# A gate on the last 21 loads: each is issued only when the load three places ahead has landed

## The chip, the cores and the metric

The kernel runs as one program on the 8 cores of one Trainium2 chip. Cores 0 to 3 form one die, cores 4 to 7 the other. Every core computes its own 1250 of the 10000 output rows and exchanges nothing with the others. The metric is the device time in microseconds of the slowest core, so one late core sets it. The engines are called PE (matrix multiplication; PEld is its weight load), ACT (scalar engine), DVE (vector engine) and SP (here it only issues transfers). A transfer is spread over 16 DMA engines, and each of them raises the transfer's semaphore by one when its share is in place; a wait for 16 is a wait for the last of them.

## The reference

```python
h0 = maximum(layernorm(x), 0)                    # 10000 x 128
h  = item_feat @ W_item.T + b_item               # 10000 x 128
b  = h0 @ W_user.T + b_user
out = x + relu(adj @ h + b)                      # adj is 10000 x 10000, float32
```

Nearly all of the bytes are adj: a core reads its 1250 rows, transposed, as 50 MB. Each float32 operand of the large product is split into a rounded high part and a low remainder, and three products are summed: high by high, low weights by high, high weights by low.

## The kernel before

**Tiles and pieces.** The 10000 items (the contraction) are cut into 78 tiles of 128 and a tail of 16. Tiles 0 to 71 are one piece each, 128 by 1250 elements (640,000 bytes). The last six tiles are cut by output bank, so that the three banks end one after the other: pieces 72 to 74 are bank 0 (two tiles by 512 columns, 1024 columns each), pieces 75 to 77 are bank 1 (the same size), pieces 78, 79 and 80 are bank 2 (678, 452 and 226 columns). That makes 81 pieces.

**Loads.** `LOADS` (line 50) says how the pieces are fetched: 2 loads of one piece, 29 of two pieces each (pieces 2 to 59), then 21 of one piece each (pieces 60 to 80). So loads 31 to 42 fetch pieces 60 to 71, and loads 43 to 51 fetch pieces 72 to 80. All go through `load_pieces` (line 282), issued by SP, in order. A load waits until the 12-piece ring `a_ring` has room: `low_done` counts pieces that DVE is through with, and a load whose last piece is i needs i - 11 of them. SP also issues the item blocks (`load_items`, line 276, one for each six tiles) between the loads; the last, for group 12, stands behind load 32. After load 51 SP issues the three stores of the result (line 303).

**One piece on the engines.** ACT waits for the piece's load to have landed (line 312 and following) and writes the high part into `high_ring` (line 318, 8 pieces). DVE subtracts and writes the low part into `low_ring` (line 392, 6 pieces). PE multiplies (line 476): 3 products with the high part of h, 3 with its low part, 3 for the low part of the piece (2, 2 and 2 for a piece of one bank and two tiles). Each group of six tiles also needs its h: 12 recorded matmuls on PE (line 469, group 12 just ahead of piece 63), an addition and a subtraction on DVE (lines 377 and 384) and a copy on ACT (line 311).

**The end.** `finish_bank` (line 396) adds x and the relu on DVE. Bank 0 is finished between the low parts of pieces 75 and 76; banks 1 and 2 after the last low part. PE multiplies the low parts of pieces 78 to 80 last. The order on each engine is written out in the code; nothing is scheduled at run time.

Of the kernel before, what the change touches and what calls it, by code (L numbers as in the profile page):

```python
# [25 lines left out]
TILES = N_ITEM // P  # L26
# [23 lines left out]
LOADS = [(t,) for t in range(2)] + [(t, t + 1) for t in range(2, TILES - 18, 2)]  # L50
# [5 lines left out]
A_UNITS, HIGH_UNITS, LOW_UNITS = 12, 8, 6  # L56
# [71 lines left out]
def load_cols(load):  # L128
    return sum(piece_cols(PIECES[i]) for i in LOADS[load])
# [5 lines left out]
def pieces_before(i, units):  # L135

    return max(i + 1 - units, 0)


def raw_at(i):  # L140

    first = LOADS[LOAD_OF[i]][0]
    return first % A_UNITS * UNIT + sum(piece_cols(PIECES[k]) for k in range(first, i))
# [22 lines left out]
def build(nc, adj_blocks, adj_tail, x_rows, item_groups, first_cols, later_cols, out):  # L166
    ctx = ExitStack()
    with ctx:
# [3 lines left out]
        def sem(name):  # L172
            return ctx.enter_context(nc.semaphore(name))
# [40 lines left out]
        a_in = [sem(f"a_in{s}") for s in range(A_UNITS)]  # L214
# [44 lines left out]
        def group(tensor, slots, g):  # L259

            at = g % slots * GROUP_COLS
            return tensor[:, at:at + GROUP_SIZES[g] * HID]
# [11 lines left out]
        @block.sync  # L274
        def _(sp):
            def load_items(g):
                if g > ITEM_SLOTS:
                    sp.wait_ge(h_multiplied, g - ITEM_SLOTS + 1)
                sp.dma_start(group(item_ring, ITEM_SLOTS, g),  # L279
                             item_groups[g * P:(g + 1) * P, :]).then_inc(item_in[g % ITEM_SLOTS], 16)  # L280

            def load_pieces(load):
                pieces, cols = LOADS[load], load_cols(load)
                if pieces_before(pieces[-1], A_UNITS):
                    sp.wait_ge(low_done, pieces_before(pieces[-1], A_UNITS))
                source = adj_blocks[BLOCK_AT[load]:BLOCK_AT[load + 1]].rearrange("(p c) -> p c", p=P)[:, 0:cols]
                at = raw_at(pieces[0])
                sp.dma_start(a_ring[:, at:at + cols], source).then_inc(a_in[load % A_UNITS], 16)  # L288

            sp.dma_start(first[:, :], first_cols).then_inc(first_in, 16)  # L290
            sp.dma_start(xr[:, :], x_rows).then_inc(x_in, 16)
            sp.dma_start(later[:, :], later_cols).then_inc(later_in, 16)
            for load, pieces in enumerate(LOADS):
                for g in range(1, GROUPS):
                    if LOAD_BEFORE[g] in pieces:
                        load_items(g)
                load_pieces(load)
                if TAIL_LOAD in pieces:
                    sp.dma_start(tail_raw[:, :], adj_tail).then_inc(tail_in, 16)
            for b in range(BANKS):  # L300
                sp.wait_ge(bank_finished, b + 1)
                cols = slice(BANK_AT[b], BANK_AT[b] + WIDTHS[b])
                sp.dma_start(out[:, cols], xo[:, cols]).then_inc(out_stored, 16)
            sp.wait_ge(out_stored, BANKS * 16)

        @block.scalar
        def _(act):
# [6 lines left out]
            def high_piece(i):  # L314
                act.wait_ge(a_in[LOAD_OF[i] % A_UNITS], (LOAD_OF[i] // A_UNITS + 1) * 16)
                if pieces_before(i, HIGH_UNITS):
                    act.wait_ge(piece_used, pieces_before(i, HIGH_UNITS))
                nc.scalar.activation(ring(high_ring, HIGH_UNITS, i), raw(i),  # L318
                                     ACT.Copy).then_inc(high_done, 1)
# [289 lines left out]
```

## Time and profile before

| | us |
|---|---|
| median of 3 runs (lowest to highest) | 183.85 (182.95 to 183.95) |
| the profiled execution, its own time | 183.32 |
| its span, slowest core (core 0) | 181.6 |
| spans of the 8 cores | 179.4 to 181.6 |
| PE busy on core 0 | 171.6 (95%) |
| DVE busy | 141.0 (78%) |
| ACT busy | 115.6 (64%) |
| DMA: data moved, mean rate | 56.95 MB, 314 GB/s |

The time of an execution is the slowest core's span and 1.7 us around it (183.32 less 181.6). The busy share of an engine is an average over the whole span; what bounds a stretch is read from the waits in that stretch. In the windows below, the DMA column is the mean busy share of the 16 DMA engines and can read a little above 1, since a packet counts for the window in which it started.

### The profile page before, as it was taken

Reading aid. Unit: us, or ns where it says so; the run is one execution under the profiler, and the core shown is the slowest. Engines: PE = TensorE matmul, PEld = TensorE weight load, DVE = VectorE, ACT = ScalarE, POOL = GpSimd, SP = SyncE. Lnnn points to the kernel's source line nnn. Section 1 sums busy time; section 2 is a strip of 40 time slices with the busy share of each in tenths; the row PEclk is TensorE's granted clock in tenths of the full one; section 3 lists DMA queues with packets and bytes.
Section 4 is the critical chain, followed back from the end, with each engine's and each line's share of the span. In section 5 each row is a group of like instructions: output and inputs, shape, how many; then the busy total and the mean of one; then the engine's idle time right before and its main releaser. Section 6 shows DMA issues by size and latency. Waiting matters only on the chain.

```text
span 181.6 us, 2411 instructions; the slowest of 8 cores (179.4 to 181.6 us)
## 1 busy us (share of the span) xinstructions
PE 171.6 (95%) x896; PEld 142.0 (78%) x896; DVE 141.0 (78%) x138; ACT 115.6 (64%) x117; POOL 0.2 (0%) x4
## 2 busy tenths in 40 slices
PE   6767999999999999999999999999999999999993
PEld 4556888687777788888888888887878888888663
DVE  2079199677799959959797897796877979888693
ACT  3055479956998965736765565566766756857560
POOL 0000000000000000000000000000000000000000
DMA  4999999999999999999999999999999999999622
GB/s 125 263 304 339 359 321 349 328 349 342 342 324 343 353 324 344 353 332 335 310 330 350 330 344 347 335 331 346 338 333 338 337 323 341 338 338 328 219 81 83
DMA packets 10123, 56.95 MB, mean 314 GB/s; under 512 B 1136, under 2 KB 1520, under 8 KB 6400
## 3 DMA queue, kind: packets, MB, share of 16 engines
q1 hardware_dynamic: 10112, 56.81, 93.5%
q8 instruction: 7, 0.11, 0.3%
q14 instruction: 4, 0.03, 0.1%
HBM read 56.16 MB, written 0.64 MB: 313 GB/s over the span
## 4 chain that ended last, share of the span: by engine, by line
DMA 54%; PE 13%; DVE 11%; ACT 10%; issue 7%; SPq 2%; DVEq 0%; ACTq 0%
DMA a_ring<-adj_blocks 54%; PE sums L476 10%; DVE low_ring L392 9%; ACT high_ring L318 8%; ACT xr L366 2%; PE h_ps L469 1%; PE sums L545 1%; DVE h_sum L377 1%; SPq L288 1%; ACT tail_moving L343 1%; PE aux L506 1%; DVE tail_moving L446 1%; SPq L279 1%; ACT h_high L311 0%; DVE xo L401 0%
## 5 line engine op out<-in xcount | busy, mean ns | idle before, releaser
L392 DVE TENSOR_TENSOR low_ring<-a_ring,high_ring 128x1250 fp32r<-128x1250 f32 (+3 forms) x81 | 111.8, 1409 | 24.7 <-ACT high_ring L318 24.4
L318 ACT ACTIVATE high_ring<-a_ring 128x1250 fp32r<-128x1250 f32 (+3 forms) x81 | 94.7, 1205 | 45.2 <-DMA a_ring<-adj_blocks 45.2
L476 PE MATMUL sums<-high_ring,h_high 128*128 128x512 f32 (+1 forms) x234 | 61.1, 368 | 2.8 <-ACT high_ring L318 2.6
L476 PE MATMUL sums<-low_ring,h_high 128*128 128x512 f32 (+1 forms) x234 | 59.6, 362 | 0.8 <-DVE low_ring L392 0.6
L476 PE MATMUL sums<-high_ring,h_low 128*128 128x512 f32 (+1 forms) x234 | 59.2, 360 | 0.0
L476 PEld LDWEIGHTS sums<-high_ring,h_high 128*128 128x128 f32 x234 | 38.9, 193 | 11.3 <-issue 5.4
L476 PEld LDWEIGHTS sums<-low_ring,h_high 128*128 128x128 f32 x234 | 38.4, 191 | 11.5 <-DVE low_ring L392 5.1
L476 PEld LDWEIGHTS sums<-high_ring,h_low 128*128 128x128 f32 x234 | 39.0, 193 | 7.2
L469 PE MATMUL h_ps<-first,item_ring 128*128 128x128 f32 x144 | 18.1, 275 | 0.0
L469 PEld LDWEIGHTS h_ps<-first,item_ring 128*128 128x128 f32 x144 | 17.0, 192 | 0.5
L377 DVE TENSOR_TENSOR h_sum<-h_ps,first 128x768 f32<-128x768 f32 x13 | 12.4, 952 | 3.7 <-PE h_ps L469 3.6
L384 DVE TENSOR_TENSOR h_low<-h_sum,h_high 128x768 fp32r<-128x768 f32 x13 | 12.4, 953 | 0.4 <-ACT h_high L311 0.4
L311 ACT ACTIVATE h_high<-h_sum 128x768 fp32r<-128x768 f32 x13 | 10.8, 831 | 1.3 <-DVE h_sum L377 1.3
L413 DVE BATCH_NORM_STATS2 stats<-xr 128x6 f32<-128x128 f32 x10 | 2.1, 281 | 6.8 <-DMA xr<-x_rows 6.8
L327 ACT ACTIVATE xo<-sums 128x512 f32<-128x512 f32 (+1 forms) x3 | 1.5, 524 | 8.9 <-PE sums L506 8.9
L512 PE MATMUL aux<-tail_moving 128*128 128x512 f32 x7 | 3.4, 652 | 1.5 <-DVE tail_moving L407 1.5
L366 ACT ACTIVATE xr<-xr,shift,rstd 128x128 f32<-128x128 f32 x10 | 4.1, 478 | 0.0
L469 PEld LDWEIGHTS h_ps<-first 128*128 128x128 f32 x12 | 2.6, 329 | 1.8 <-DMA first<-first_cols 1.8
L469 PE MATMUL h_ps<-first 128*128 128x128 f32 x12 | 2.9, 434 | 1.1 <-DMA first<-first_cols 1.1
L358 ACT ACTIVATE user_t<-aux 128x512 f32<-128x512 f32 (+1 forms) x3 | 1.6, 529 | 3.4 <-PE aux L506 3.4
L512 PEld LDWEIGHTS aux<-tail_moving 128*128 128x128 f32 x7 | 2.1, 324 | 2.0 <-DVE tail_moving L407 1.5
L506 PE MATMUL sums<-later,xr 128*128 128x128 f32 x10 | 2.4, 424 | 0.9 <-DMA later<-later_cols 0.9
(29 smaller groups left out, 22.9 us busy)
## 6 DMA issues: line engine op xcount, KB each, us to landing
a_ring<-adj_blocks SPq DMA_DIRECT2D x29, 1250.0 KB, 20.2
a_ring<-adj_blocks SPq DMA_DIRECT2D x14, 625.0 KB, 20.5
item_ring<-item_groups SPq DMA_DIRECT2D x12, 384.0 KB, 21.4
a_ring<-adj_blocks SPq DMA_DIRECT2D x6, 512.0 KB, 19.6
xr<-x_rows SPq DMA_DIRECT2D x1, 640.0 KB, 7.8
first<-first_cols SPq DMA_DIRECT2D x1, 512.0 KB, 5.2
out<-xo SPq DMA_DIRECT2D x2, 256.0 KB, 2.2
a_ring<-adj_blocks SPq DMA_DIRECT2D x1, 339.0 KB, 17.6
```

Of the source, the lines that this page charges most:

```text
L279: sp.dma_start(group(item_ring, ITEM_SLOTS, g), item_groups[g * P:(g + 1) * P, :]).then_inc(item_in[g % ITEM_SLOTS], 16)
L311: nc.scalar.activation(group(h_high, H_SLOTS, g), group(h_sum, SUM_SLOTS, g), ACT.Copy).then_inc(h_high_done, 1)
L318: nc.scalar.activation(ring(high_ring, HIGH_UNITS, i), raw(i), ACT.Copy).then_inc(high_done, 1)
L366: last = nc.scalar.activation(rows, rows, ACT.Relu, bias=shift[:, g:g + 1], scale=rstd[:, g:g + 1])
L377: nc.vector.tensor_tensor(group(h_sum, SUM_SLOTS, g).rearrange("p (t h) -> p t h", t=n), h_ps[g % 2][:, 0:n * HID].rearrange("p (t h) -> p ...
L384: nc.vector.tensor_tensor(group(h_low, H_SLOTS, g), group(h_sum, SUM_SLOTS, g), group(h_high, H_SLOTS, g).bitcast(F32), ALU.subtract).then ...
L392: nc.vector.tensor_tensor(ring(low_ring, LOW_UNITS, i), raw(i), ring(high_ring, HIGH_UNITS, i).bitcast(F32), ALU.subtract).then_inc(low_do ...
L413: last = nc.vector.bn_stats(stats[:, g, :], xr[:, g * HID:(g + 1) * HID])
L469: last = nc.tensor.matmul(h_ps[g % 2][:, cols], items[:, cols], w_item, start=True, stop=True)
L476: return nc.tensor.matmul(sums[b][:, 0:WIDTHS[b]], weights[:, at:at + HID], moving[:, lo:hi], start=start, stop=stop)
L506: last = nc.tensor.transpose(to[:, k * P:(k + 1) * P], xr[:, g * HID:(g + 1) * HID], ident)
L512: nc.tensor.matmul(aux[:, 0:WIDTHS[0]], tail_moving[:, 0:P], tail_moving[:, 0:WIDTHS[0]], start=True, stop=True)
```

## The change

Loads 31 to 51 (the pieces 60 to 80) get one more wait. Load n now also waits until load n - 3 has landed with all its 16 engines. Load 31 waits for load 28, which is one of the double loads. The function `load_pieces` is otherwise the same, and the wait for room in the ring stays.

```diff
+def loads_ahead(load):
+
+    return 3 if LOADS[load][0] >= TILES - 18 else 0
+
+
 def raw_at(i):
@@
                 if pieces_before(pieces[-1], A_UNITS):
                     sp.wait_ge(low_done, pieces_before(pieces[-1], A_UNITS))
+                ahead = loads_ahead(load)
+                if ahead:
+                    sp.wait_ge(a_in[(load - ahead) % A_UNITS], ((load - ahead) // A_UNITS + 1) * 16)
                 source = adj_blocks[BLOCK_AT[load]:BLOCK_AT[load + 1]].rearrange("(p c) -> p c", p=P)[:, 0:cols]
```

No instruction changes its place. What SP has in its queue around the first gated loads, before (a row is one transfer or several alike, with the semaphores that it waits for; 128x1250 is a load of one piece, 128x2500 of two):

```order
L288 DMA a_ring<-adj_blocks 128x2500 [waits low_done] x2
L288 DMA a_ring<-adj_blocks 128x1250 [waits low_done] x2
L279 DMA item_ring<-item_groups 128x768 [waits h_multiplied]
L288 DMA a_ring<-adj_blocks 128x1250 [waits low_done] x10
L288 DMA a_ring<-adj_blocks 128x1024 [waits low_done] x6
```

and the same place now:

```order
L296 DMA a_ring<-adj_blocks 128x2500 [waits low_done] x2
L296 DMA a_ring<-adj_blocks 128x1250 [waits a_in4,low_done]
L296 DMA a_ring<-adj_blocks 128x1250 [waits a_in5,low_done]
L284 DMA item_ring<-item_groups 128x768 [waits h_multiplied]
L296 DMA a_ring<-adj_blocks 128x1250 [waits a_in6,low_done]
L296 DMA a_ring<-adj_blocks 128x1250 [waits a_in7,low_done]
```

The rows are the same transfers in the same order; every single load has gained a wait on the semaphore of the load three places ahead (`a_in4` is load 28's, as 28 modulo 12 is 4). The item block of group 12 has no gate of its own but stands behind a gated load. At the end of SP's queue, before:

```order
L288 DMA a_ring<-adj_blocks 128x678 [waits low_done]
L288 DMA a_ring<-adj_blocks 128x452 [waits low_done]
L288 DMA a_ring<-adj_blocks 128x226 [waits low_done]
L303 DMA out<-xo 128x512 [waits bank_finished] x2
L303 DMA out<-xo 128x226 [waits bank_finished]
```

and now:

```order
L296 DMA a_ring<-adj_blocks 128x678 [waits a_in10,low_done]
L296 DMA a_ring<-adj_blocks 128x452 [waits a_in11,low_done]
L296 DMA a_ring<-adj_blocks 128x226 [waits a_in0,low_done]
L311 DMA out<-xo 128x512 [waits bank_finished] x2
L311 DMA out<-xo 128x226 [waits bank_finished]
```

The three stores stand behind the last gated load, whose gate is load 48 (`a_in0`).

## Rows read from the trace of the kernel before

**Rows 1.** Spans and mean granted clocks of the cores.
```profile
core 0: 181.6 us, clock 1.000
...
core 3: 180.2 us, clock 0.991
...
core 5: 181.4 us, clock 1.000
```

**Rows 2.** Chain that ended last, core 0: start us, us, what.
```profile
151.19 19.38 DMA a_ring<-adj_blocks
...
170.59 1.07 ACT high_ring L318
...
173.43 1.23 DVE low_ring L392
...
174.70 4.13 PE sums L476 x26
```

**Rows 3.** ACT's timeline, core 0: start us, us, instruction, idle before it.
```profile
142.77 1.25 ACT L318 ACTIVATE high_ring<-a_ring 128x1250 fp32r<-128x1250 f32 x1 [0.43 <-DMA a_ring<-adj_blocks]
...
148.41 1.25 ACT L318 ACTIVATE high_ring<-a_ring 128x1250 fp32r<-128x1250 f32 x1 [1.30 <-DMA a_ring<-adj_blocks]
...
163.25 1.25 ACT L318 ACTIVATE high_ring<-a_ring 128x1250 fp32r<-128x1250 f32 x1 [0.40 <-DMA a_ring<-adj_blocks]
...
173.37 2.47 ACT L318 ACTIVATE high_ring<-a_ring 128x1024 fp32r<-128x1024 f32 x4 [0.20 <-DMA a_ring<-adj_blocks]
```

**Rows 4.** PE's timeline, core 0, same columns.
```profile
144.84 0.74 PE L476 MATMUL sums<-high_ring,h_high 128*128 128x512 f32 x3
...
150.03 1.51 PE L469 MATMUL h_ps<-first,item_ring 128*128 128x128 f32 x12
151.29 0.82 PE L476 MATMUL sums<-high_ring,h_high 128*128 128x512 f32 x3
...
165.19 0.75 PE L476 MATMUL sums<-high_ring,h_high 128*128 128x512 f32 x3
...
177.77 0.27 PE L476 MATMUL sums<-high_ring,h_high 128*128 128x226 f32 x1
```

**Rows 5.** PE's timeline, core 3: item product of group 12.
```profile
150.08 1.51 PE L469 MATMUL h_ps<-first,item_ring 128*128 128x128 f32 x12
```

**Rows 6.** PE's timeline, core 5: item product of group 12.
```profile
150.99 1.51 PE L469 MATMUL h_ps<-first,item_ring 128*128 128x128 f32 x12
```

**Rows 7.** Stretches, core 3: length, busy by engine, granted clock, DMA share, GB/s.
```profile
core 3: us, PE busy (x) PEld busy (x) DVE busy (x) ACT busy (x) POOL busy (x), PEclk, DMA share, GB/s
...
150.00:158.00 8.00, 8.00 (x48) 6.98 (x47) 7.04 (x6) 5.62 (x5) 0.00 (x0) 1.00 1.00 332
...
170.00:176.00 6.00, 6.00 (x31) 4.99 (x30) 5.87 (x8) 3.54 (x5) 0.00 (x0) 1.00 0.26 98
```

**Rows 8.** Stretches, core 0, same columns.
```profile
160.00:166.00 6.00, 6.00 (x33) 5.08 (x32) 5.15 (x4) 4.46 (x4) 0.00 (x0) 1.00 1.00 329
...
169.00:170.00 1.00, 1.00 (x5) 0.57 (x4) 0.28 (x1) 0.69 (x1) 0.00 (x0) 1.00 0.83 258
170.00:171.00 1.00, 0.99 (x4) 0.47 (x4) 0.94 (x1) 0.41 (x1) 0.00 (x0) 1.00 0.63 225
171.00:172.00 1.00, 0.94 (x3) 0.53 (x4) 0.31 (x1) 0.65 (x1) 0.00 (x0) 1.00 0.31 118
...
173.00:174.00 1.00, 1.00 (x4) 0.83 (x5) 1.00 (x2) 0.80 (x2) 0.00 (x0) 1.00 0.13 51
```

**Rows 9.** Transfers by kind, core 0: issuer, count, KB each, us to landing.
```profile
a_ring<-adj_blocks SPq DMA_DIRECT2D x14, 625.0 KB, 20.5
...
a_ring<-adj_blocks SPq DMA_DIRECT2D x6, 512.0 KB, 19.6
...
first<-first_cols SPq DMA_DIRECT2D x1, 512.0 KB, 5.2
out<-xo SPq DMA_DIRECT2D x2, 256.0 KB, 2.2
```

**Rows 10.** SP's waits, core 0: total us, times, longest us.
```profile
SPq L288 <- DVE low_ring L392: 127.7, 45, 8.5
```

## The prediction

> **What bounds the kernel now.** I read the spans of the cores first, since only the slowest counts: core 0 has 181.6 us and core 5 is 0.2 behind it [rows 1]. The profiled execution took 183.32 us, which is 1.7 more than core 0's span; the median of the runs shown is 183.85. The sum below is made against 183.32.
>
> Then the chain that ended last on core 0. The reader is to see a landing at 170.57 (151.19 + 19.38), a copy on ACT, DVE's low part at 173.43 and then 26 matmuls back to back [rows 2]. The landing is load 46 (piece 75): the timeline of ACT has the copies of pieces 61, 63, 71 and then 77 to 80 at 142.77, 148.41, 163.25 and 173.37, each right behind a landing [rows 3], and the copy at 170.59 is two ahead of the one at 173.37. So by the chain the kernel waits for memory up to the end.
>
> The timeline of PE says something else of the same stretch. Piece 60, the first gated one, is multiplied from 144.84, the item product of group 12 at 150.03, piece 63 from 151.29, piece 71 from 165.19 [rows 4]. From 151.29 to 165.19 are eight pieces, so 1.74 us each; on core 3 PE is busy for all of each stretch, at the same granted clock of 1.00 [rows 7], and does the same work no faster. PE is running behind its inputs: piece 61 was copied by 144.02 and used one piece after 144.84, at 146.57 (2.5 us later), piece 63 was copied by 149.66 and used at 151.29 (1.6 us later), piece 71 was copied by 164.50 and used at 165.19 (0.7 us later) [rows 3, 4]. Only in the last pieces has that store of work gone, and PE busy reads 0.99 and 0.94 of a microsecond between 170 and 172 [rows 8].
>
> **How much an earlier landing can give.** Core 3 shows PE without gaps: from its item product of group 12 at 150.08 to its end at 180.2 are 30.1 us [rows 1, 5]. That is the floor from this point, for no engine's work is changed. Core 0 starts the same product at 150.03, so its floor is 180.1, 1.5 below what it took. Core 5 starts it at 150.99, so its floor is 181.1, only 0.3 below its 181.4 [rows 1, 6]. When the product is reached is set by pieces up to 62, and PE has been behind its inputs since before piece 60; the gate cannot move that. The slowest core can therefore come down from 181.6 to 181.1 and no further: at most 0.5 us, whatever the gate does for memory.
>
> **The change part by part.** It removes and moves nothing. It adds 21 waits, on SP, which today waits for DVE on these loads anyway (127.7 us over 45 waits) [rows 10]. The wait's own cost on SP is nothing: SP issues one load in about 1.8 us and has no other work.
>
> *What the gate holds back.* A load of 625 KB takes 20.5 us from issue to landing, one of 512 KB takes 19.6 [rows 9]. At 329 GB/s [rows 8] 640,000 bytes need 1.9 us and 524,288 bytes 1.6 us, so ten or more loads stand in the queue. With the gate there are three. The wait always comes into force, as three loads are some 5.7 us and the ring allows 20.
>
> *Does the slowest DMA engine run dry?* Load n is issued when n - 3 has landed, and then n - 2 and n - 1 are still to come: 3.8 us of work (3.1 for the small loads). Against it stands the round trip from issue to landing without the moving of bytes. No load of before was issued into an empty queue beside a busy memory, so I bound it. The stores of 256 KB take 2.2 us [rows 9]; less 0.8 for 262,144 bytes at 329 GB/s that is 1.4. The first transfer of the program takes 5.2 us for 512 KB [rows 9]; less 1.6 that is 3.6, the other end. Three loads cannot take less than the round trip and one load's bytes. With 1.4: (1.4 + 1.6) / 3 = 1.0 us a load, below 1.6, no cost. With 3.6: (3.6 + 1.6) / 3 = 1.73 against 1.6, so 0.13 each over loads 43 to 46, 0.5 us, and nothing for the 625 KB loads, (3.6 + 1.9) / 3 = 1.83 against 1.9. I take the near end, 1.4, since the stores are issued into a queue that the kernel has already warmed. Term: 0, ends 0 and +0.5.
>
> The Trainium skill, DMA: Bandwidth & Descriptors, section Latency and other measured facts, gives HBM access 0.2 us on average and 2 us at high load, and calls it the main part of a transfer's fixed cost of about 2 us. By that rule the fixed cost beside eight loading cores would be some 3.8 us, an estimate from the page, and the small loads would come to 1.8 us each, about +0.8 us up to load 46; the store's 2.2 us in all does not show such a cost, but it ran when memory was quiet.
>
> *What it does to the leading DMA engines.* The 16 engines are not level. From 169 on some are through with the whole queue (DMA share 0.83, then 0.63, 0.31), while loads 46 to 48 land only from 170.6 to 173.4 [rows 2, 3, 8]. So the first engine is some 4 to 5 us ahead of the last. Behind the gate an engine can be ahead by at most three load times less the round trip and its own load: with 1.4 for the first and the load at 381 GB/s (the pace of the few in 171 to 172, below) for the second, 4.7 - 1.4 - 1.4 = 1.9 us on small loads and 5.7 - 1.4 - 1.7 = 2.6 on large ones. The leading engines will idle. Does that speed up the lagging ones? The rows at the end answer in part: rate by share is 329 GB/s at share 1.00, 225 / 0.63 = 357 at 0.63, 118 / 0.31 = 381 at 0.31 [rows 8]. With 37% of the engines idle the rest run 8% faster. So memory is shared only a little; mostly an engine's pace is its own. If 10 to 15% idle, the lagging ones gain about 2 to 3% over the some 30 us between the landings of load 31 (about 141) and load 46, 0.6 to 0.9 us of earlier landing. Against that an engine that is ahead can no longer save up for a slow spell; the lead taken away is 4.5 - 2.3 = 2.2 us, and none to all of it may be paid. Value taken: the two cancel, 0. Ends for the landing: -0.9 and +2.2.
>
> *From landing to end.* On core 0 a later landing of load 46 costs its full size, an earlier one gives up to 1.5; on core 5 it gives 0.3. For the slowest core: ends -0.5 and +2.2 (+2.7 with the round trip's end added).
>
> *The last loads and the stores.* Load 51 is now issued when load 48 lands, 173.4 [rows 3]. With 1.4 and 0.35 for its 116,000 bytes it is there at 175.1, and PE wants piece 80 at 177.77 [rows 4]: hidden. With 3.6 it is there at 177.3, and copy and subtraction would bring it some 0.3 us too late. Term 0, ends 0 and +0.3. The store of bank 0 stands behind it on SP; DVE ends bank 0 just ahead of the low part at 173.43 [rows 2], so it is issued at about 173.5 either way and has until 181 to land. The item block of group 12 goes out with load 32 and keeps its place in the queue between loads 32 and 33, hence its landing.
>
> **Sum.** 0 (waits) + 0 (round trip) + 0 (levelled engines) + 0 (last loads) = no change: 183.3 by the profiled execution; the runs' median is 0.5 above it, and I set 183.6 between the two.
>
> **Rivals.**
> *The engines level out and landings come earlier.* For: the DMA engines stand at share 0.13 to 0.83 in the last microseconds while PE has gaps; the pace of the rest rises a little. Against: PE's own floor on core 5. Time: 183.32 - 0.5 = 182.8. Chance 0.20, and since it ends at the 0.5% bound against the median, about half of it would read as faster.
> *The gate costs throughput (slower).* One engine after another has a slow spell, at the gated loads 31 to 48 with the small ones the worst, and the lead that covered it is gone; what is late next is ACT's copy of pieces 74 to 77 and PE behind it, which has no store of work left there. It decides from a landing of load 46 later than 171, as each 0.1 us then goes to the end in full. Half of the lead lost is +1.1, with the round trip's end +0.5: 183.32 + 1.6 = 184.9. For: the pace of an engine is mostly its own. Against: the slowest engine always has two loads in its queue. Chance 0.24.
> *The gate does nothing, since the wait is already fulfilled.* Against: 20 us to landing and the ring's ten loads. It would also give no change. Chance 0.02.
> The forecast has 0.54.
>
> **How the numbers follow.** 0.5% is 0.9 us, about what a measurement of this kernel can tell from no change. Faster: 0.10 of the first rival and 0.03 from the forecast, 0.13. Slower: 0.22 of the second and 0.03 of the forecast, 0.25. Within: 0.62. Range: from 182.6 (the floor 182.8 and a little of the runs' spread) to 185.1 (the slower case at 184.9, and half of what lies above it left out).
>
> **What would show it.** Right: issue to landing of the 625 KB loads falls from 20 to about 6 us; the DMA share between 145 and 168 is somewhat under 1 and falls off more steeply after 170; core 0's load 46 lands within 0.5 us of 170.6; the item product of group 12 still starts at about 150 to 151; PE's waits in the last 10 us stay near 1 us. The levelling is shown by the landing of load 46 before 170 with PE without gaps up to the end. The cost is shown by idle time of ACT on the gated loads that grows from piece to piece, with PE waiting for the high or low part ahead of piece 74. The prediction is wrong if the round trip of a gated load exceeds 3.6 us, or if the share falls and the rate does not hold at 320 GB/s.

## The result: 1.3% slower

The changed kernel takes 186.17 us (median of 6 runs, 185.43 to 186.66) against 183.72 us (182.95 to 184.35, 6 runs) before. The ratio is 1.0129, 95% interval 1.0094 to 1.0164: slower, by about 2.4 us. I had forecast no change, 183.6 us with a range of 182.6 to 185.1; the case I gave a quarter, the gate that costs throughput, came about, and with a larger size than its 184.9.

In the profiled execution (186.25 us) every core is slower than in the one of before. The spans of the cores after, as in [rows 1]:

```profile
core 0: 182.5 us, clock 0.991
core 1: 183.6 us, clock 0.990
core 2: 183.0 us, clock 0.991
core 3: 181.3 us, clock 0.989
core 4: 184.5 us, clock 0.981
core 5: 184.0 us, clock 0.991
...
```

The transfers by kind, page of the slowest core after (core 4), which answer to [rows 9]:

```profile
a_ring<-adj_blocks SPq DMA_DIRECT2D x14, 625.0 KB, 6.8
...
a_ring<-adj_blocks SPq DMA_DIRECT2D x6, 512.0 KB, 6.6
```

The gate does what it says: issue to landing falls from 20 to under 7 us. SP's waits on core 4 (total us, times, longest) show what now holds the loads back (L293 is the gate, L296 the wait for room in the ring); before there was one such row of 45 waits for DVE [rows 10]:

```profile
SPq L296 <- DVE low_ring L400: 95.3, 26, 7.7
SPq L293 <- DMA a_ring<-adj_blocks: 50.3, 21, 11.0
```

The chain that ended last on core 4 (start us, us, what) now steps from landing to gate to landing, in every third load up to load 44:

```profile
148.99 6.03 DMA a_ring<-adj_blocks
155.02 0.02 issue
155.04 0.02 SPq L293
155.06 0.03 issue
155.09 6.08 DMA a_ring<-adj_blocks
161.17 0.02 issue
161.19 0.02 SPq L293
161.21 0.39 issue
161.59 7.57 DMA a_ring<-adj_blocks
169.16 0.02 issue
169.18 1.07 ACT high_ring L326
170.25 0.14 issue
170.38 1.16 PE sums L484 x4
...
171.55 10.23 PE sums L484 x44
```

The gate's own time is 0.02 us, and for most loads 0.05 us with the issue; the cost is that each link of this chain, one set of three loads, takes 6.0 to 7.6 us, where three 625 KB loads need 5.7 at memory's pace and three 512 KB loads 4.7. The longest, 7.6 us, is load 44 (piece 73): 15 of its 16 engines had landed within 5.4 us of its issue, the last one 2.2 us later, and loads 45 and 46 show the same (15 engines by 5.6 and 5.3 us, the last by 7.2 and 6.9).

Stretches of core 4 after (length, busy us by engine, granted clock, DMA share, GB/s):

```profile
145.00:150.00 5.00, 5.00 (x32) 4.38 (x32) 3.54 (x3) 2.30 (x2) 0.00 (x0) 1.00 0.85 241
150.00:155.00 5.00, 5.00 (x30) 4.29 (x29) 4.78 (x5) 2.70 (x3) 0.00 (x0) 1.00 1.01 334
155.00:160.00 5.00, 5.00 (x28) 4.18 (x26) 4.19 (x4) 3.93 (x4) 0.00 (x0) 1.00 0.88 273
160.00:165.00 5.00, 5.00 (x25) 3.80 (x24) 3.50 (x4) 3.26 (x4) 0.00 (x0) 1.00 0.99 294
...
168.00:170.00 2.00, 0.19 (x1) 0.00 (x0) 0.00 (x0) 0.82 (x1) 0.00 (x0) 1.00 0.48 193
170.00:172.00 2.00, 1.61 (x5) 1.12 (x6) 1.72 (x2) 1.62 (x3) 0.00 (x0) 0.86 0.87 248
172.00:174.00 2.00, 2.00 (x6) 1.52 (x6) 1.96 (x2) 1.61 (x2) 0.00 (x0) 0.50 0.82 236
174.00:176.00 2.00, 2.00 (x9) 1.58 (x8) 0.79 (x2) 0.18 (x1) 0.00 (x0) 0.79 0.88 225
176.00:178.00 2.00, 2.00 (x10) 1.43 (x9) 1.28 (x2) 1.34 (x2) 0.00 (x0) 1.00 0.46 143
```

Two of the same stretches on core 4 before:

```profile
145.00:150.00 5.00, 5.00 (x32) 4.38 (x31) 4.18 (x4) 2.57 (x3) 0.00 (x0) 1.00 1.00 326
...
155.00:160.00 5.00, 4.99 (x27) 3.97 (x26) 4.43 (x4) 4.71 (x5) 0.00 (x0) 1.00 1.01 358
```

The reader is to see two things. The rate falls to 241, 273 and 294 GB/s, with one stretch of 334 between them, although the DMA engines still read 0.85 and more busy. Over all 8 cores from 145 to 165 the share is 0.95 and the rate 295 GB/s, where they were 1.00 and 335. The busy share counts the time that packets took, and packets took longer: 256 ns for one of 5000 bytes from 145 to 160, mean of all cores, against 235 before. And PE has 0.19 us of work between 168 and 170; before, its idle time from the item product of group 12 to the end was at most 0.28 us on any core.

From the landing records (the time at which each of the 16 engines raises a load's semaphore), averaged over the 8 cores of the profiled execution, in us from each core's start; the spread is from the first engine to the last, at load 46:

| | load 42 lands | load 46 | load 48 | spread | slowest span |
|---|---|---|---|---|---|
| before | 162.9 | 169.6 | 172.3 | 5.6 | 181.6 |
| after | 163.5 | 171.1 | 175.2 | 1.9 | 184.5 |

Load 42 is 0.7 us late, load 46 1.4 us, load 48 2.9 us; the slowest span of this execution grew by 2.9 us too, the median time by 2.4. The item product of group 12 starts at 149.4 on average, as before (149.5), so the whole loss lies behind it.

### The profile page after: what moved, and what is told of

Same layout as the page of the kernel before. It is cut to its first block, busy times and chain, and to the rows that moved or that the text cites. A ratio compares the mean times of both kernels' runs of the same rounds, so it can differ in the third digit from the quotient of the medians.

```text
span 184.5 us, 2432 instructions; the slowest of 8 cores (181.3 to 184.5 us)
## 1 busy us (share of the span) xinstructions
PE 171.2 (93%) x896; PEld 141.2 (77%) x896; DVE 140.9 (76%) x138; ACT 115.7 (63%) x117; POOL 0.2 (0%) x4
## 4 chain that ended last, share of the span: by engine, by line
DMA 66%; PE 11%; DVE 7%; issue 6%; ACT 6%; SPq 4%; ACTq 0%; DVEq 0%
DMA a_ring<-adj_blocks 66%; PE sums L484 10%; DVE low_ring L400 5%; ACT high_ring L326 5%; SPq L296 2%; SPq L284 1%; PE h_ps L477 1%; DVE tail_moving L454 1%; DVE h_sum L385 1%; ACT h_high L319 0%; ACT tail_moving L351 0%; PE aux L514 0%; DVE h_low L392 0%; SPq L300 0%; SPq L299 0%
## 5 line engine op out<-in xcount | busy, mean ns | idle before, releaser
L484 PE MATMUL sums<-low_ring,h_high 128*128 128x512 f32 (+1 forms) x234 | 60.7, 367 | 1.1 <-DVE low_ring L400 1.0
L409 DVE SCALAR_TENSOR_TENSOR xo<-sums,xo 128x512 f32<-128x512 f32 (+1 forms) x3 | 1.8, 590 | 1.7 <-PE sums L484 1.7
```

The lines of the kernel that those rows point to most:

```text
L484: return nc.tensor.matmul(sums[b][:, 0:WIDTHS[b]], weights[:, at:at + HID], moving[:, lo:hi], start=start, stop=stop)
```

## The experiments

Theory A: with a gate k places back, k loads share one time from issue to last landing, and if that time is longer than memory's for k loads, the difference is lost in each turn of the loop. Rival B: a gate costs by the lead that it takes from the leading engines, judged by the spread of the landings. Rival C: the waits themselves, or SP's longer code. Ratios are against the kernel before on the same chip at the same time; medians of different chips and times are not compared, since that kernel's own median lay between 183.4 and 186.6 us. Where no more is said, the edit is to the changed kernel's function.

**How far back, first four and six.**

```diff
-    return 3 if LOADS[load][0] >= TILES - 18 else 0
+    return 4 if LOADS[load][0] >= TILES - 18 else 0     # gate4; 6 in gate6
```

> The gate looks four loads back instead of three. Theory A (loop): with the gate a set of k loads takes one time from issue to last landing, and on the small loads of the changed kernel that time is about 5.7 us, so three loads give 1.9 us each where memory gives one in 1.6. With four in the loop 5.7 to 6.3 us give 1.4 to 1.6 each: nearly the whole cost goes, 183.7 to 184.5. Rival B (lost lead: any gate that holds the leading engines back costs in proportion to the lead it takes): four back still takes a good part of the 4 to 5 us lead, about half of the cost stays, 184.8 to 185.2. Rival C (the extra waits themselves, or SP's longer code): as with three back, 186.2.

> The gate looks six loads back. Theory A (loop): 6 loads need 9.4 us at memory's pace, far above one issue to landing, so no cost: 183.3 to 184.1. Rival B (lost lead): the lead allowed is about 6 us, more than the engines have, no cost either. Rival C (the waits themselves): 186.2. If levelling helps at all, it would show here as up to 0.5 us below the kernel before, 183.2.

gate4: ratio 0.996 (0.9934 to 0.9986). gate6: 0.9995 (0.9964 to 1.0026). C falls: 21 waits are the same 21 waits. B as I had put it falls too: four back takes nearly the whole lead (spread at load 46 1.9 us, as with three back) and costs nothing; it gains. The gain has its own place. In gate4 load 46 lands on average at 168.2 and load 48 at 171.2, 1.5 and 1.1 us earlier than before. Part of that is the execution (this one was the fastest of its eight); counted from the item product of group 12, load 48 lands after 22.8 us before and after 21.9 in gate4. Core 6, the slowest of gate4 at 180.1 us, in stretches:

```profile
155.00:160.00 5.00, 5.00 (x28) 4.24 (x27) 4.27 (x4) 3.55 (x4) 0.00 (x0) 1.00 0.98 323
160.00:165.00 5.00, 5.00 (x28) 4.21 (x28) 4.12 (x3) 3.74 (x4) 0.00 (x0) 1.00 1.06 336
...
170.00:172.00 2.00, 2.00 (x10) 1.65 (x9) 1.87 (x3) 1.35 (x2) 0.00 (x0) 1.00 0.95 313
```

The rate stays above 310 GB/s, between 170 and 172 as well, where core 0 of before had 225 and 118, with a third and then two thirds of its engines already through [rows 8]; and PE has no gap. The chain that ended last in gate4 is PE's own:

```profile
149.75 1.34 PE h_ps L477 x12
151.10 25.91 PE sums L484 x135
```

That is the first rival of the prediction: the engines level, the landings come earlier, and PE's floor stops the gain. gate6 lands load 48 at 171.8, with a spread of 3.7 us at load 46.

**Which loads.**

```diff
-    return 3 if LOADS[load][0] >= TILES - 18 else 0
+    return 3 if LOADS[load][0] >= TILES - END_TILES else 0                  # small_only: loads 43 to 51
+    return 3 if TILES - 18 <= LOADS[load][0] < TILES - END_TILES else 0     # big_only: loads 31 to 42
```

> Gate three back on loads 43 to 51 only, the pieces cut by bank. In the changed kernel's profile load 42 lands on average 0.7 us later than before, load 48 2.9 us later, so most of the delay arises on the small loads. Theory A (loop): the small loads are those for which three in flight are too few, so most of the cost stays, 185.4 to 186.2. Rival (the cost builds up evenly over the 18 single loads as lead is lost): a third to a half of it, 184.6 to 184.9.

> Gate three back on loads 31 to 42 only; loads 43 to 51 are free again. Theory A (loop): three loads of 625 KB take 6.3 us or so from issue to landing against 5.7 us at memory's pace; once the engines' lead is used up this costs 0.2 us a load, about 0.7 us at load 42, of which PE's store of work hides most on the cores that have one: 183.7 to 184.5. Rival (even build-up): 185.2 to 185.6.

small_only: 1.011 (1.0079 to 1.0141). big_only: 1.0078 (1.0054 to 1.0102). The small loads alone bring most of the cost, as A has it. For big_only the ratio, which is 1.4 us, lies above A's estimate and below the even build-up: I had thought that PE's store of work would hide more. On average load 42 lands 0.5 us later than before and load 48, at 173.0, 0.7 us. The cost sits on the slowest core: core 5 has 1.4 us of gaps on PE behind its item product and ends at 183.2, while the mean of the other seven is 180.9 against 180.5 before. The two costs add up to more than the whole (1.9% against 1.3%). Each of the two kernels pays once for bringing the engines level and for PE's store of work, which the change pays once in all; that reading is argued, not tested, and each of the two rests on four runs.

**The loop by itself.** One and two back.

```diff
-    return 3 if LOADS[load][0] >= TILES - 18 else 0
+    return 1 if LOADS[load][0] >= TILES - END_TILES else 0     # gate1_small
+    return 2 if LOADS[load][0] >= TILES - 18 else 0            # gate2
```

> Gate one back, on loads 43 to 51 only: each of them is issued into an empty queue while the other cores load too. This measures the round trip by itself. In the changed kernel load 51 (113 KB, the queue nearly empty) took 2.35 us from issue to its last engine. Theory A (loop: round trip, bytes and spread add up): that plus about 1.1 to 1.3 us for the rest of 512 KB, 3.4 to 3.6 us a load, so load 48 lands near 184 and the time is 194 to 197. Rival (the round trip of 3.6 us that the first transfer of the program shows): 3.6 + 1.6 = 5.2 us a load, load 48 near 194, time 205 or more. Rival B (only the lead matters): at most the 5 us of lead are lost, below 189.

> Gate two back on loads 31 to 51. Theory A: two loads share one issue-to-landing of some 5.2 to 5.6 us (2.0 round trip, 1.3 to 1.7 own bytes, about 2 spread), 2.6 to 2.8 us a load against 1.6 and 1.9; over 18 loads 15 us more, less 3 us of work in the queue at the start: 192 to 199. Rival B (lost lead alone): not more than the whole lead of 5 us, below 189.

gate1_small: 201.9 us (one run, so without an interval; its spans are 195.2 to 200.2). gate2: 197.1 us (one run), inside the 192 to 199 of theory A. Both lie far above the 189 that rival B allows. Transfers by kind, gate1_small, then gate2:

```profile
a_ring<-adj_blocks SPq DMA_DIRECT2D x6, 512.0 KB, 3.6
...
a_ring<-adj_blocks SPq DMA_DIRECT2D x1, 339.0 KB, 2.8
```

```profile
a_ring<-adj_blocks SPq DMA_DIRECT2D x14, 625.0 KB, 5.6
...
a_ring<-adj_blocks SPq DMA_DIRECT2D x6, 512.0 KB, 4.4
```

gate1_small measures the disputed cost in part: a 512 KB load issued into an empty queue takes 3.6 us on the slowest core, 2.0 more than its bytes at memory's pace. So the round trip is 2.0 us there, between my two ends of 1.4 and 3.6. But all cores are gated at once, and core 6 moves only 126 GB/s from 163 to 196 instead of some 330; the round trip beside a memory at full pace is not measured by it. The Trainium skill, DMA: Bandwidth & Descriptors, section Latency and other measured facts, has a fixed cost of about 2 us, which agrees. It calls memory access, 2 us at high load, the main part of that cost. My 3.8 added it on top; no run here shows whether anything comes on top at full load.

The time itself, 201.9, missed my 194 to 197. Load 48 lands at 184.0 on average, where I had put it, but loads 49 to 51, gated too, take 8.1 us more, and core 6 lands its last at 195.0. Core 6 had one load of 4.1 us, and PE after its gaps is granted 0.91 of full speed over the stretch from 163 to 196 instead of 1.00.

Over all cores, loads 43 to 48, from the landing records:

| gate | issue to first engine's landing | issue to last landing | a load | memory's time for the set (1.57 each) | lost in a turn |
|---|---|---|---|---|---|
| 1 back | 2.9 | 3.5 | 3.5 | 1.6 | 1.9 |
| 2 back | 3.4 | 4.6 | 2.3 | 3.1 | 1.5 |
| 3 back (the change) | 3.8 | 5.6 | 1.9 | 4.7 | 0.9 |
| 4 back | 4.5 | 6.4 | 1.6 | 6.3 | 0.1 |

This table is the finding. If a round trip of 2.0 us were simply hidden behind the loads already in the queue, two back would hide it but for 0.3 us (3.5 - 1.6 = 1.9 us against one load's 1.6), and three back entirely. Instead the further loads in flight take only 0.4, 0.6 and 0.8 us off the loss. The first engine lands later with each, and the spread to the last grows from 0.6 to 1.2, 1.8 and 2.0 us.

Where in the loop the time goes is only in part shown. With the gate 3 back a load is issued on average 1.8 us before the first engine is through with the load ahead of it, and 3.7 us before the last; 2 back it is 1.0 and 2.3, 4 back 2.8 and 4.9. Against a round trip of 2.0 us the first engines run dry two back and, by a little, three back, and none does four back; that fits. The last engine is not dry on average even three back, so its lateness needs something more: a longer round trip at full load, or slow spells of single engines like the one at load 44 on core 4. Each load in flight covers more of both, and no run here separates them.

**What the fastest tail could give.** The kernel before, without gate, loads 43 to 51 cut to 64 columns each; the kernel leaves out the rest of their data.

```diff
+                if load >= 43:
+                    source, cols = source[:, 0:64], 64
                 sp.dma_start(a_ring[:, at:at + cols], source).then_inc(a_in[load % A_UNITS], 16)
```

> The kernel before, without gate, but loads 43 to 51 fetch only 64 of their columns, so the last pieces land as if memory were free (the rest of their data is left out). It measures what the fastest possible landing of the tail can give. Theory (PE's floor): the spans end 30.1 us after the item product of group 12 on every core, slowest core about 181, time 182.5 to 183.2. Rival (memory bounds the end, as the chain of waits reads): several microseconds less, below 181.

tail_tiny: 0.9969 (0.9938 to 1.0000), 182.9 us. The tail, 3.8 MB of a core's 57, is cut to 0.3 MB and lands by 164 instead of 174, and the kernel gains 0.3%. Three of its spans:

```profile
core 1: 178.5 us, clock 0.990
...
core 5: 180.8 us, clock 0.972
core 6: 178.6 us, clock 0.990
```

On cores 1, 5 and 6 the item product of group 12 starts at 148.5, 150.8 and 148.7, so they end 30.0, 30.0 and 29.9 us after it, the 30.1 of the prediction; on all 8 cores it is 29.9 to 30.2, without a gap on PE. The chain of waits of before passed through the landing of load 46, and yet memory was worth about half a microsecond there.

**Five back.**

```diff
-    return 3 if LOADS[load][0] >= TILES - 18 else 0
+    return 5 if LOADS[load][0] >= TILES - 18 else 0
```

> Gate five back on loads 31 to 51. Four back gave a ratio of 0.996 and cut the engines' spread at load 46 from 5.6 to 1.9 us; six back gave 1.000 and a spread of 3.7. Theory A with levelling: five back costs nothing in the loop and levels in part (spread 2.5 to 3), 182.6 to 183.2, ratio 0.996 to 0.999. Rival (four back was chance): 183.4, no difference.

gate5: 0.9983 (0.996 to 1.0006), spread at load 46 3.2 us, load 48 at 171.8. The spread is between those of four and six back, as expected; the landing of load 48 is that of gate6, and the interval includes one.

How fast a core reaches the item product of group 12 differs from execution to execution; in these the mean of the cores is 149.2 to 150.4 us, without order by the gate. The time from there to the end of the span is therefore the cleaner measure (one profiled execution each, mean of 8 cores, us):

| no gate | 1 back (from load 43) | 2 back | 3 back | 4 back | 4 back again | 5 back | 6 back | tail_tiny |
|---|---|---|---|---|---|---|---|---|
| 31.2 | 47.4 | 42.7 | 33.8 | 30.3 | 30.3 | 30.5 | 30.9 | 30.1 |

Three back costs 2.6 us, four back gives 0.9 of the 1.1 us that there are to have. The time shows less of the 0.9, since the slowest core sets it: of the two slowest before, core 5 had only 0.3 us of room by its floor [rows 1, 5, 6].

**The same count of loads, twice the bytes.**

```diff
-LOADS = [(t,) for t in range(2)] + [(t, t + 1) for t in range(2, TILES - 18, 2)]
-LOADS += [(i,) for i in range(TILES - 18, N_PIECES)]
+LOADS = [(t,) for t in range(2)] + [(t, t + 1) for t in range(2, TILES - END_TILES, 2)]
+LOADS += [(i,) for i in range(TILES - END_TILES, N_PIECES)]
...
-    return 3 if LOADS[load][0] >= TILES - 18 else 0
+    return 3 if TILES - 18 <= LOADS[load][0] < TILES - END_TILES else 0
```

> Tiles 60 to 71 are fetched two to a load (6 loads of 1.25 MB instead of 12 of 625 KB), gated three back; the loads of the last six tiles have no gate. Against the gate three back on loads 31 to 42 alone (ratio 1.008) the number of loads in the loop is the same and only the bytes in flight are doubled. Theory A (what counts is issue-to-landing time against the memory time of what is in flight): 3 x 3.8 = 11.5 us against about 8 to 9: no cost, ratio 0.997 to 1.002, about 183.6. Rival (the wait for the last of 16 engines costs at every gated load, whatever its size): 1.003 to 1.008.

pairs_gate3: 1.0013 (0.9987 to 1.0039), against 1.0078 for big_only, with which it shares the tiles and the three places. With twice the bytes in flight the wait for the last of 16 engines costs nothing, as A has it. But it also joins loads that were single before, so it is not a pure doubling: singles_early below shows that single loads cost by themselves, so a part of the difference from big_only may be that. And its cores reach the item product of group 12 at 151.6 on average, 2.1 us later than before, and then end 30.3 us after it. The same wait without a cost is better shown by gate4.

**Is there a better version?** The gate four back once more, and already from tile 36.

```diff
-LOADS = [(t,) for t in range(2)] + [(t, t + 1) for t in range(2, TILES - 18, 2)]
-LOADS += [(i,) for i in range(TILES - 18, N_PIECES)]
+LOADS = [(t,) for t in range(2)] + [(t, t + 1) for t in range(2, TILES - 42, 2)]
+LOADS += [(i,) for i in range(TILES - 42, N_PIECES)]
...
-    return 3 if LOADS[load][0] >= TILES - 18 else 0
+    return 4 if LOADS[load][0] >= TILES - 42 else 0     # gate4_early; TILES - 18 in singles_early
```

> Loads of one piece and a gate four back already from tile 36 on instead of 60. If levelled engines bring earlier landings, PE's gaps before the item product of group 12 shrink too and the whole last half moves: PE had gaps of about 1 us between 120 and 140 in the kernel before, so 182.0 to 182.6, ratio 0.990 to 0.995. Rival (four loads only just cover the loop, and over 36 gated loads an engine's longer stalls come through more often): as with the gate from tile 60 on or worse, 0.996 to 1.003.

> The gate four back from tile 60 on once more, beside the others on one chip. It gave 0.996 (0.9934 to 0.9986). Theory (levelling gives up to PE's floor): again 0.994 to 0.998. Rival (chance): 1.000.

> Loads of one piece from tile 36 on, but the gate four back only from tile 60 on. The same gate from tile 36 on gave 1.005, the gate from tile 60 on with double loads before it 0.997. If the 24 gated loads of tiles 36 to 59 cost (four in flight only just cover the loop), this is near 0.997, at most 0.999. If the cost lay in fetching tiles 36 to 59 one by one (twice as many transfers), it stays near 1.005.

gate4_again: 0.9969 (0.9943 to 0.9995); with the first time that makes four back a small but repeated gain of 0.3 to 0.4%, the best version here. Load 48 lands 21.8 us after the item product of group 12, against 21.9 in gate4 and 22.8 before, but at 172.2 from the start, no earlier than before: in this execution the product came at 150.4 on average, on core 5 only at 153.2, and core 5, with no gap on PE behind it, was the slowest (183.2 us). gate4_early: 1.0052 (1.0023 to 1.0082). singles_early, on another chip: 1.0096 (1.0068 to 1.0124). So my expectation for the early gate fell, and the one for the cause as well: it is fetching tiles 36 to 59 one by one that costs, since the kernel without the 24 gates there is no faster. Whether those gates took back a part of the cost is not shown: the two intervals overlap, and the chips differ. Why single loads cost is not settled. Nothing here tells whether it is the shorter packets (5000 bytes instead of 10000), the number of transfers, or the finer steps in which the ring is refilled.

## Why the prediction was wrong

- **What bounds the kernel: right.** PE's floor of 30.1 us from the item product of group 12, and so about 0.5 us to gain, was confirmed by tail_tiny (0.9969, and 29.9 to 30.2 us on all cores) and reached by gate4 (0.996 and 0.9969). The item product still started at 148.3 to 150.4, as foreseen.
- **The gate comes into force, and SP's wait itself is free: right.** 0.02 us in the chain, and C fell with gate4.
- **Round trip, "Term: 0, ends 0 and +0.5": this step failed.** The round trip was a little longer than taken (2.0 instead of 1.4, measured with memory at less than half its pace), but that alone was not the error; with 2.0 my formula (round trip + one load's bytes) / 3 gives 1.2 us and still no cost, and with my far end of 3.6 it gives 1.73. The formula is only a lower bound, and I used it as the cost. It treats the 16 engines as one and leaves out the spread between them (1.8 us), for which the gate waits in each turn. I leaned on it again in the second rival, "the slowest engine always has two loads in its queue": that is so on average (3.7 us of work, when the leading engines have 1.8), and the last landing is late all the same. By the formula with 2.0 the loop's time would be 3.6 us, well under memory's 4.7 for three loads; measured it is 5.6 from issue to last landing, 1.9 a load against memory's 1.57. Over loads 43 to 48 that is (1.95 - 1.57) x 6 = 2.3 us by the landings of loads 42 and 48, and before load 42 another 0.7.
- **Levelled engines, "Value taken: the two cancel, 0": the direction was open, and both signs are there.** Levelling gives: gate4, with the same spread as the change, lands load 48 0.9 us earlier, counted from the item product of group 12, and 1.0 us in gate4_again. I had derived 0.6 to 0.9 us for it and then set a loss of lead of about the same size beside it. The spread taken away costs nothing as such: four back takes as much of it and loses nothing. What exists is the loop's loss, in the other term.
- **From landing to end: the critical load moved.** I followed load 46, which is late by 1.4 us on average. On core 0 it met my sign of being right, 170.44 against 170.6, while its load 48 landed at 174.79 instead of 173.34. On core 4 two paths meet within 0.2 us. By the chain above PE works without a wait from load 44's landing (169.16) on, partly at a low clock (last section). By load 48, piece 77 is copied from 176.66 to 177.72, DVE starts its low part at 177.75 and takes 1.2 us, and PE multiplies that at once, at 179.03; the end comes 7.8 us after the copy starts. ACT's timeline of core 4, then a row of PE's:

```profile
169.18 1.06 ACT L326 ACTIVATE high_ring<-a_ring 128x1024 fp32r<-128x1024 f32 x1 [3.43 <-DMA a_ring<-adj_blocks]
...
173.12 1.06 ACT L326 ACTIVATE high_ring<-a_ring 128x1024 fp32r<-128x1024 f32 x1 [0.39 <-DMA a_ring<-adj_blocks]
176.66 2.19 ACT L326 ACTIVATE high_ring<-a_ring 128x1024 fp32r<-128x1024 f32 x3 [2.48 <-DMA a_ring<-adj_blocks]
179.94 0.39 ACT L326 ACTIVATE high_ring<-a_ring 128x226 fp32r<-128x226 f32 x1 [1.09 <-DMA a_ring<-adj_blocks]
```

```profile
179.03 0.73 PE L484 MATMUL sums<-low_ring,h_high 128*128 128x512 f32 x2
```

- **Last loads: hidden, as I had it, with less room than thought.** Load 51 now lands 2.35 us after its issue on average; less 0.35 for its bytes that is a round trip of 2.0, inside 1.4 to 3.6. On core 4 piece 80 is copied at 179.94 and multiplied at 180.71.
- **The second rival** had the sign and the place (the small loads worst, PE without a store of work) and named the late copies of pieces 74 to 77; its mechanism was slow spells of single engines with the covering lead gone. The lead by itself costs nothing (gate4), and 1.1 us of its 1.6 came from half of that lead. The slow spell is there on the slowest core: one engine of 16 held back load 44 by 2.2 us. I gave it 0.24 because its counter-argument was the formula above.
- **My sign of being wrong came in.** It was a share that falls and a rate that does not hold at 320 GB/s; from 145 to 165 they were 0.95 and 295.

## What to carry to other kernels

A gate on in-flight transfers must leave more in flight than round trip over memory time says: measure issue to last landing at the depth wanted, divide by the depth, and compare with memory's time for one load. Here four loads of 512 KB (2.1 MB) were enough, three (1.6 MB) lost 0.4 us a load, and three of 625 KB (1.9 MB) lost 0.2 (2.1 us each against 1.9). With that depth kept, the gate levelled the DMA engines and the last loads landed about 1 us earlier, counted from the same point of the program, for the same bytes. And a chain of waits that ends in a landing does not say what the landing is worth; the other engine's back-to-back stretch does.

## What was not expected of the hardware

PE's clock. After its stand between 168 and 170 on core 4 the granted clock reads 0.86, then 0.50 (1.2 GHz of 2.4) and 0.79, and is back at 1.00 from 176 on (the stretches above). PE's timeline there:

```profile
170.38 0.71 PE L484 MATMUL sums<-high_ring,h_high 128*128 128x512 f32 x2 [2.19 <-ACT high_ring L326]
...
172.57 1.05 PE L484 MATMUL sums<-high_ring,h_high 128*128 128x512 f32 x2
173.42 1.05 PE L484 MATMUL sums<-high_ring,h_low 128*128 128x512 f32 x2
...
176.42 0.63 PE L484 MATMUL sums<-high_ring,h_high 128*128 128x512 f32 x2
...
177.87 0.71 PE L484 MATMUL sums<-high_ring,h_high 128*128 128x512 f32 x2
```

Piece 73 takes from 170.38 to 172.57 and piece 74 to 175.01, 2.2 and 2.4 us instead of 1.4, so PE loses up to 1.8 us while the clock is low. It cost the span at most 0.2 us here: piece 77's copy is ready at 177.72 (176.66 + 1.06), and PE, late as it was, starts on it at 177.87. Any more of it would have come on top.

The busy share of the DMA engines is no measure of the rate. When engines were through with their queue the rest moved more, 357 to 381 GB/s for a full share [rows 8]. With the gate, over all cores from 145 to 165, a full share moved less, 295 / 0.95 = 311 against 335 before. Single stretches of core 4 scatter: 241 / 0.85 = 284 and 236 / 0.82 = 288, but 193 / 0.48 = 402 between 168 and 170, where few engines were at work. That packets take longer (256 ns instead of 235) is shown; why they do is not.
